# GpSimd waits for the first norm ahead of its fills of ones, and fills the means' constant with the identity

**Profiler page.** How to read it: one execution, slowest core, us unless ns; L and a number is a source line. 1 busy time by engine, 2 the same in 40 slices (tenths; PEclk the granted TensorE clock), 3 DMA queues, 4 the chain that set the end, 5 groups by cost and what they waited for, 6 DMA issues and landing times.

```text
span 112.4 us, 2284 instructions
## 1 busy us (share of the span) xinstructions
PE 106.1 (94%) x876; PEld 81.1 (72%) x876; DVE 90.5 (81%) x181; ACT 72.9 (65%) x130; POOL 50.6 (45%) x83
## 2 busy tenths in 40 slices
PE   6995999999996999999999999999999999999990
PEld 6973888898885556576867668666868867758880
DVE  5599996979989988999989898955789976685231
ACT  1983898669867989966386897588983345241300
POOL 7893983977999602100015131852585352400000
PEclk9999999999999999999999999999999999999999
DMA  2999982377076102920000000000000000002205
GB/s 59 380 372 349 341 323 99 132 272 298 0 285 242 50 5 78 385 104 0 6 6 0 0 0 12 0 0 0 0 6 0 0 0 0 0 0 99 93 0 187
DMA packets 8468, 11.75 MB, mean 105 GB/s; under 512 B 713, under 2 KB 5002, under 8 KB 8458
## 3 DMA queue, kind: packets, MB, share of 16 engines
q1 hardware_dynamic: 7912, 11.09, 27.6%
q10 hardware_dynamic: 546, 0.53, 1.4%
HBM read 4.21 MB, written 1.05 MB: 47 GB/s over the span
## 4 chain that ended last, share of the span: by engine, by line
PE 79%; DVE 12%; ACT 3%; DMA 3%; issue 1%
PE unit L742 26%; PE unit L842 14%; PE unit L832 9%; PE unit L816 8%; PE unit L851 5%; PE unit L899 3%; PE unit L898 3%; PE unit L897 3%; DMA xs<-x 3%; DVE xn L620 2%; PE unit L858 2%; PE unit L786 2%; ACT probs L525 2%; DVE kstack L606 2%; PE unit L884 1%; PE unit L822 1%
## 5 line engine op out<-in xcount | busy, mean ns | idle before, releaser
L664 DVE TENSOR_REDUCE rowmax<-unit 128x4 f32<-128x1024 f32 x32 | 37.6, 1218 | 3.7 <-PE unit L816 3.6
L525 ACT ACTIVATE probs<-unit 128x1024 f32<-128x1024 f32 x32 | 31.4, 1027 | 5.7 <-PE unit L832 5.4
L842 PE MATMUL unit<-probs,vaug 128*32 128x256 f32 x256 | 16.7, 384 | 0.0
L832 PE MATMUL unit<-qstack,kstack 64*128 64x256 f32 x128 | 13.8, 308 | 1.0 <-DVE rowmax L664 0.8
L832 PEld LDWEIGHTS unit<-qstack,kstack 64*128 64x128 f32 x128 | 9.2, 185 | 6.4 <-issue 2.7
L816 PE MATMUL unit<-kstack,qstack 63*128 63x256 f32 x128 | 12.8, 299 | 0.1
L430 POOL TENSOR_TENSOR un<-uT,rden 128x256 f32<-128x256 f32 x8 | 5.0, 621 | 16.8 <-DVE rden L674 16.7
L816 PEld LDWEIGHTS unit<-kstack,qstack 63*128 63x128 f32 x128 | 9.1, 185 | 3.2 <-ACT probs L525 1.1
L842 PEld LDWEIGHTS unit<-probs,vaug 128*32 128x32 f32 x256 | 6.9, 109 | 5.0 <-issue 0.2
L742 PE MATMUL unit<-wf,x2T 128*128 128x136 f32 (+1 forms) x40 | 8.1, 345 | 0.0
L742 PE MATMUL unit<-xT,wq 128*128 128x256 f32 x32 | 7.9, 389 | 0.0
(11 more groups left out here) (145 smaller groups left out, 223.5 us busy)
## 6 DMA issues: line engine op xcount, KB each, us to landing
kstack<-k_hi SPq DMA_DIRECT2D x8, 256.0 KB, 2.5
qstack<-q_hi SPq DMA_DIRECT2D x8, 256.0 KB, 2.5
xs<-x SPq DMA_DIRECT2D x4, 256.0 KB, 6.2
kstack<-k_lo SPq DMA_DIRECT2D x4, 256.0 KB, 2.5
qstack<-q_lo SPq DMA_DIRECT2D x4, 256.0 KB, 2.3
cT<-ctxT SPq DMA_DIRECT2D x3, 256.0 KB, 6.9
out<-xs SPq DMA_DIRECT2D x3, 256.0 KB, 2.2
wf<-wffn SPq DMA_DIRECT2D x1, 648.0 KB, 5.8
```

The lines of the kernel that those rows point to most:

```text
L525: act.activation(probs[:, n % NPAIR], unit[BANK["attn", b, i] // 2][:], ACT.Exp, scale=SCALE)\
L664: dve.tensor_reduce(rowmax[:, b % 2, :, :, i].rearrange("p t j -> p j t"), unit[BANK["max", b, i] // 2][:], AX.X, ALU.max).then_inc(done[" ...
L832: ins = pe.matmul(pair[:, j, t], kstack[b][rows, i, t * P:(t + 1) * P], qstack[b][rows, i], start=True, stop=True)
L842: ins = pe.matmul(dst[QUAD * j:QUAD * (j + 1), i % 2], vaug[:, b % NVALUE, t, 4 * i + j], probs[:, n % NPAIR, j % 2, t], start=(t == 0), s ...
```

**Old kernel.**

| what | value |
|---|---|
| time, median of 3 | 114.2 us |
| the profiled execution's own time | 114.14 us |
| its span | 112.4 us |
| TensorE matmuls busy | 106.1 us (94%) |
| VectorE busy | 90.5 us (81%) |
| ScalarE busy | 72.9 us (65%) |
| GpSimd busy | 50.6 us (45%) |
| TensorE idle before the transposes of xT:0, waiting for VectorE | 1.2 us |
| the only other waits of TensorE in the first 40 us | 1.1 us (the warm-up's ones), 0.8 us (a row maximum, near 36 us) |
| load of wf (648 KB), from issue to landing | 5.8 us |
| VectorE's statistics instruction on 128x256 (L593), mean of one | 412 ns |
| VectorE's fill kfill:0 (L606) | 5.42 to 7.18 us |
| GpSimd's rs1:0, last instruction (L421) | 5.81 us, 0.71 us long |
| first reader of the ones (ScalarE, L513) | 14.80 us |
| granted TensorE clock | 0.998 |

**Task.**

```python
x = x + xattn(layernorm(x), ctx, Wq, bq, Wk, bk, Wv, bv, Wo, bo)
x = x + ffn(layernorm(x), G, gate_w, up_w, down_w, lora_A, lora_B)

# xattn, 16 heads of 16
Q = query @ Wq.T + bq;  K = key_value @ Wk.T + bk;  V = key_value @ Wv.T + bv
attn = softmax(einsum('bhsd,bhtd->bhst', Q, K) * 0.25)
out = einsum('bhst,bhtd->bhsd', attn, V) @ Wo.T + bo

# ffn, E = 8 experts, the two best of a row
scores = softmax(einsum('bsh,he->bse', x, G));  w = the top 2 of scores, 0 elsewhere
gated = silu(einsum('bsh,efh->bsef', x, gate_w)) * einsum('bsh,efh->bsef', x, up_w)
out = einsum('bsef,bse,ehf->bsh', gated, w, down_w)
    + einsum('bser,bse,ehr->bsh', einsum('bsh,erh->bser', x, lora_A), w, lora_B)
```

**Modification.** GpSimd makes the identity first of all, and fills the constant `mean` with it. The stage `ones` keeps its place behind `rs1:0`, but begins with a wait for VectorE's `n1:0`. TensorE's `mean` and `mlow` wait for `ident` in place of `ones`. The list of ScalarE's stages is only wrapped anew.

```diff
     "gpsimd": """
-        qfill:0 qfill:2 earlier ident rs1:0 ones wkl rs1:1 wvl rs1:2 clo:2 klo:1 rs1:3 xo:1 qlo:1 xo:0 xo:3
+        ident qfill:0 qfill:2 earlier rs1:0 ones wkl rs1:1 wvl rs1:2 clo:2 klo:1 rs1:3 xo:1 qlo:1 xo:0 xo:3 clo:3
...
                 if name == "ident":
                     pool.memset(mhalf[:], -0.5)
+                    pool.memset(mean[:], 1.0 / D)
                     link(pool.memset(ident[:], 0.0))
...
                 if name == "ones":
-                    pool.memset(mean[:], 1.0 / D)
+
+                    wait(pool, "n1", 0)
                     for n in range(NVALUE):
                         ins = pool.memset(vaug[:, n, :, :, HD:QUAD], 1.0)
                     ins.then_inc(done["ones"], 1)
...
                 if name == "mean":
-                    wait(pe, "ones")
+                    wait(pe, "ident")
                     wait(pe, "ws")
...
                 if name == "mlow":
-                    wait(pe, "ones")
+                    wait(pe, "ident")
                     wait(pe, "wsl")
```

More of the change, by code:

```diff
@@ L65 @@
     "scalar": """
[L66 to L70, removed]
+        c:0 wq bo qfill:1 wkh kfill:1 xTE:0 khi:0 wvh chi:2 qhi:0 n1:1 vE:0 wfh khi:1 xTE:1 kw:1 bp vE:1 n1:2
+        qhi:1 qw:1 vE:2 xTE:2 chi:3 n1:3 khi:2 kw:2 qhi:2 qw:2 mrE:0 xTE:3 khi:3 kw:3 qhi:3 e:0.0 qw:3 e:0.1-3
+        mrE:1 e:0.4-7 e:1.0-6 mrE:2 vE:3 x2hi:0 e:1.7 x2w:0 e:2.0-2 lowE:0 e:2.3-7 mrE:3 th:0.0 ex:0 th:0.1
+        e:3.0-1 e:3.3 e:3.2 e:3.4-5 x2hi:1 x2w:1 e:3.7 e:3.6 lowE:1 x2hi:2 x2w:2 lTE:0 ex:1 hTE:0 th:1.1 lowE:2
+        ex:2 th:1.0 th:2.0 lTE:1 x2w:3 th:2.1 hTE:1 lowE:3 ex:3 th:3.1 lTE:2 hTE:2 th:3.0 hTE:3 lTE:3
     """,
@@ L80 @@
     "gpsimd": """
-        qfill:0 qfill:2 earlier ident rs1:0 ones wkl rs1:1 wvl rs1:2 clo:2 klo:1 rs1:3 xo:1 qlo:1 xo:0 xo:3
-        clo:3 klo:2 xo:2 qlo:2 klo:3 wfl qlo:3 um:0.0 um:0.1 x2lo:0 um:1.0 um:1.1 rs2:0 um:2.0 wl:0 wh:0 rs2:1
-        um:2.1 um:3.0 x2lo:1 rs2:2 x2lo:2 um:3.1 wl:1 wh:1 wl:2 rs2:3 wh:2
+        ident qfill:0 qfill:2 earlier rs1:0 ones wkl rs1:1 wvl rs1:2 clo:2 klo:1 rs1:3 xo:1 qlo:1 xo:0 xo:3 clo:3
+        klo:2 xo:2 qlo:2 klo:3 wfl qlo:3 um:0.0 um:0.1 x2lo:0 um:1.0 um:1.1 rs2:0 um:2.0 wl:0 wh:0 rs2:1 um:2.1
+        um:3.0 x2lo:1 rs2:2 x2lo:2 um:3.1 wl:1 wh:1 wl:2 rs2:3 wh:2
     """,
```

**Effect.** The edit saved 1.1% of the run time.

The kernel with the change took 112.89 us (median of 4 runs, 112.87 to 113.2) against 114.22 us before; the ratio is 0.9894, with a 95% interval from 0.9882 to 0.9907. That is 1.2 us by the ratio, and 1.3 us by the medians. The range held the time, and the forecast of 113.1 us was 0.2 us too high. In some executions of most versions the granted clock drops (its mean from 30 to 50 us was 0.91 in the four that were profiled, those of experiments 1, 5, 9 and 11) and the time is about 1.5 us longer; the others are called undisturbed here, and of those four profiles only the first 20 us are read, where the clock is 1.00.

A forecast was written before the change was run, and what follows sets the result against it. The prediction took TensorE to bound the kernel: 114.2 us, less 1.2 us at the transposes of xT:0, plus 0.1 us for slack lost to a later load of x, gives 113.1 us, with a range of 112.7 to 113.9 us.

The forecast's parts named there:

- The norm is held by GpSimd: First norm on VectorE: its 2.37 us come from GpSimd's accesses beside it; alone it is done before 8.0 us, not 9.47.
- The rival, that the norm takes its 2.4 us by itself: First norm: 2.4 us whatever GpSimd does, TensorE gains nothing, rs1:1 up to 1.5 us later, 114.6 us; slower: chance 0.06.
- The bound of 0.85 us: First norm on VectorE: alone its two instructions need at most 0.85 us; a statistics instruction of the same shape takes 0.41 us.
- The gain at the transposes, 1.2 us: TensorE ahead of xT:0: goes straight from k:0 into the transposes, which started at 9.61 us, gaining 1.2 us.
- the other limit: TensorE ahead of xT:0: k:0 ends at 8.40 us, and the transposes follow straight behind it.
- The amount given back, 0.1 us: Behind the transposes: VectorE may wait for a later load of x; a tenth or two may be lost, 0.1 us counted.
- a later load of x: VectorE, moved forward, may wait a little for it, eating slack put below 1 us; a tenth or two may be lost.
- The forecast net gain of 1.1 us: Whole kernel: 1.2 us won at the transposes less 0.1 us lost behind them, from 114.2 to 113.1 us.
- The postponed fills and the next block's deviation (`rs1:1`): GpSimd: ones end near 9.4 us, before their reader at 14.8 us; wk_lo near 10.7 us, ahead of rs1:1, which moves little.

The follow-up runs named there:

- experiments 1: Kernel before plus only GpSimd's wait for n1:0; the constant mean stays in the stage ones, and TensorE's mean waits for that stage: 113.44 us, ratio 0.9944.
- 5: The change with GpSimd's subtraction wk_lo put between rs1:0 and the fills, so that it runs beside the norm while the fills still wait: 113.26 us, ratio 0.9933.
- 9: The change with SyncE's load of ctx 3 (256 KB) put behind the four stack transfers of sequence 0: 113.16 us, ratio 0.9831 to the kernel before.
- 11: The change itself, unaltered, measured once more on the same chip: 113.13 us, ratio 0.9877 to the kernel before.

**Why the prediction was right.**

**The main cause.** TensorE is the bound of this kernel and stood idle for 1.21 us ahead of the transposes of the first normalised block. The first norm, two VectorE tensor_scalar instructions of 128x256, took 2.37 us, because each was held until GpSimd's work beside it had ended. With GpSimd waiting, the same two instructions take 0.55 us, TensorE begins the transposes at 8.30 us instead of 9.61 us, and the kernel takes 112.89 us instead of 114.22 us. Leaving the wait out and keeping the rest of the change gave 114.35 us; the wait without the moved constant gave 113.44 us. The two parts belong together: the wait makes the gain, and the constant, made early, keeps TensorE's `mean` from waiting for the postponed fills.

**The norm is held by GpSimd.** Right. The prediction read it from the overlap of the two engines' rows alone. That it is holding, not a shared bandwidth, the runs showed: with only the three fills beside the norm, one of its instructions took 1.106 us and ended 0.16 us behind the last fill, and the other took 0.396 us; with only GpSimd's subtraction wk_lo beside it, 1.116 us, ending 0.15 us behind wk_lo, and 0.401 us. The rival, that the norm takes its 2.4 us by itself, is refuted by the 0.55 us. The bound of 0.85 us, from another instruction of the same shape, was safe: the norm took 0.55 us, and 0.74 us in a variant in which it started earlier.

**Which form meets which.** The norm written as scalar_tensor_tensor, with two inputs, took 0.75 us in the midst of GpSimd's fills, with no wait at all, and the kernel 113.18 us. Two-input instructions are held by GpSimd's reads: before, the sum of two slices of wf, 128x136, took 1.34 us beside the subtraction wv_lo (the rows below), and after, 0.29 us.

```profile
12.61 1.34 DVE L647 TENSOR_TENSOR low<-wf 128x136 f32<-128x136 f32 x1
```

```profile
12.53 1.27 POOL L397 TENSOR_TENSOR wv_lo<-wv,wv_hi 128x512 fp32r<-128x512 f32 x1
```

This agrees with the Trainium skill, SBUF — State Buffer, section Who interferes with whom: VectorE and GpSimd share one pair of ports by an exclusive lock, which tensor_scalar in a two-port mode takes against any GpSimd instruction, while an instruction with two inputs meets only GpSimd instructions that read. The trace agrees with who is held and by what (1.106 us, 0.75 us, 1.34 us); that the mode is the reason, no run here shows.

**The gain at the transposes, 1.2 us.** Right in mechanism and nearly in size: two profiles of the change have 1.31 us (transposes at 8.30 us, in an execution of 113.2 us) and 1.17 us (at 8.44 us, in one of 114.31 us whose granted clock fell only behind 30 us). The prediction took the other limit for fixed, the end at 8.40 us of TensorE's first product with the context, `k:0`. It is not: `k:0` follows a warm-up of 13 passes, and in the profiles with these passes it began anywhere between 5.8 and 6.8 us. It also lets the transposes in sooner than its recorded end: where it began at 6.52 us, as before the change, they began at 8.25 us. Which of the two limits holds changes from one execution to another. In the profile at 113.2 us the warm-up was early (`k:0` at 5.99 us), and the norm was the later one, since x had arrived 0.5 us late; in the other `k:0` began at 6.71 us and the norm had long been done. So the slower executions of the change, at 113.05 to 113.2 us, are not all late warm-ups; one of them is a late load of x, and the others were not profiled. With 11 warm-up passes the kernel took 112.91 us, the same.

**The amount given back, 0.1 us.** Here the prediction was lucky. It expected VectorE to wait for a later load of x and to lose a tenth or two by it. VectorE did wait, 0.47 us, and no run shows a cost of that. What cost was not thought of: with everything 1.4 us earlier, the first products for the row maxima caught up with the DMA queue. They read q_lo, the low part of the queries, from a stack that a transfer fills, and in the profile at 113.2 us they waited 0.35 us for it, since it took 3.5 us to land instead of 2.3 us. That is more than the 0.1 us, and only 0.96 us of the 1.31 us were left. In the other profile of the change this wait is absent, and the products began 1.33 us earlier than before. In eight of the nine profiles that were taken at the full granted clock the kernel's time less the start of these products is 95.12 to 95.18 us, before the change too (in the ninth a VectorE fill had been put in the way), so everything that was won was won ahead of them; by that the median of 112.89 us stands for a start near 17.75 us, 1.3 us earlier than before (an estimate). The forecast net gain of 1.1 us lies between the two profiles: it has a loss of 0.1 us behind the transposes, where one had 0.35 us and the other none.

**What q_lo waits for.** Issuing it 0.7 us earlier won nothing (112.95 us; it took 4.0 us to land), with the DMA engines full until 17 us. With only the load of the fourth context, 256 KB, moved behind it, it landed 2.8 us after its issue at 14.11 us; with that load in its old place, 3.5 us after an issue at 14.02 us. That the kernel gains by this alone was left open by the four times at the full granted clock (112.32, 112.41, 113.13 and 113.19 us). Together with the earlier q_lo and the shorter warm-up the wait was gone, and the kernel took 112.45 us. The prediction looked at the slack of the engines and forgot that of the transfers.

**The postponed fills and the next block's deviation (`rs1:1`).** Right. GpSimd began rs1:1 at 10.87 us, earlier than the 11.10 us of before, since it had been waiting for VectorE there. Holding back an engine that would only have waited later cost nothing here.

**Not foreseen:** two more VectorE instructions lost their overlap, since both engines moved against each other. The sum of the slices went from 1.34 to 0.29 us, and the scaling of the output weights wo from 0.87 to 0.34 us. With the norm's 1.82 us that is 3.4 us, where VectorE's busy time fell by 3.2 us, from 90.5 to 87.3 us, with no work removed. What the two are worth in the kernel's time was not run by itself. With the two-input norm they took 0.87 and 0.89 us, and the profiled execution still took 112.82 us.

**What to carry to other kernels.**

When an instruction takes several times what its shape takes elsewhere, look for what another engine did in the same microseconds, and whether it ends just behind the end of that: then a wait, or another form of the instruction, can be worth more than a faster one. Put the wait on the engine that would be idle later anyway, and look through everything that hangs on the stage that you postpone. After moving the whole program forward by a microsecond, look for its next limit in the transfers as well as in the engines: a load not needed until later can stand in the way of a transfer that is needed now.

**What was not expected of the hardware.**

- A VectorE tensor_scalar did not get in between the three fills of 0.52 us each that GpSimd did back to back; it was held for the chain (1.106 us) and got in where the chain ended.
- The addition of the one-row bias (1x256, two inputs) took 0.41 us in the profile before, and 1.52 to 1.54 us in the six profiles in which it started within 0.05 us of GpSimd's subtraction cT_lo. No loss from it is seen: five of these six profiles are of versions in which TensorE has no wait behind it before 34 us, or only the one for q_lo. A tiny instruction can be held as long as a large one.
- The holding goes both ways: where wk_lo began at 8.82 us beside VectorE's two-input sum of wf (8.66 to 9.34 us), GpSimd's instruction took 1.65 us instead of 1.28 us.
- The warm-up's matmuls of 128x128 took 421 ns (the median) or 275 ns (the shortest), at a granted clock of 1.00 in the records throughout. With 13 passes the first product behind them, k:0, started between 5.8 and 6.8 us from one execution to another.
- The same transfer of 256 KB (q_lo into its stack) took 2.3, 2.8, 3.5 or 4.0 us to land, in profiles that differ in when it was issued and in what was issued ahead of it.
